# Value products and each expert's third row tile in two column groups of TensorE

**Profile.** One profiled execution on the slowest core, in us unless ns is written; L12 is line 12 of the kernel. 1 busy time (PEld: TensorE's weight loads), 2 busy tenths in 40 slices (PEclk: granted clock), 3 DMA queues, 4 the chain that ended last, 5 costly groups with the idle time before them and its releaser, 6 DMA issues.

```text
span 795.6 us, 14603 instructions
## 1 busy us (share of the span) xinstructions
PE 702.0 (88%) x4876; PEld 588.5 (74%) x4876; DVE 600.9 (76%) x1515; ACT 486.5 (61%) x1132; POOL 400.5 (50%) x618
## 2 busy tenths in 40 slices
PE   4889999957769999999999999999995888999996
PEld 4689999954456677666767766676774758999996
DVE  5846675635969999999999999999996775666751
ACT  2235565521477888787887878888885134556551
POOL 1543224325536667676666766666761045432342
PEclk9989999986959999999999999999999769999999
DMA  9967648950000000000000000000000024875411
GB/s 206 349 196 220 196 139 248 253 143 9 0 1 2 1 1 1 2 1 1 1 1 2 2 1 2 1 1 1 2 1 1 27 73 153 241 207 165 142 18 14
DMA packets 47088, 60.17 MB, mean 76 GB/s; under 512 B 6351, under 2 KB 41377, under 8 KB 47008
## 3 DMA queue, kind: packets, MB, share of 16 engines
q1 hardware_dynamic: 38576, 51.01, 20.6%
q0 software_dynamic: 8448, 8.35, 5.8%
HBM read 44.67 MB, written 17.90 MB: 79 GB/s over the span
## 4 chain that ended last, share of the span: by engine, by line
PE 57%; DVE 14%; ACT 13%; issue 10%; POOL 3%; DMA 3%; POOLq 0%; SPq 0%; DVEq 0%; ACTq 0%
PE ps L997 9%; ACT exps_ L714 8%; PE ps L958 7%; DVE nmax L1255 6%; PE ps L875 5%; PE ps L876 5%; PE ps L877 5%; PE ps L972 5%; PE ps L859 4%; PE ps L858 4%; PE ps L857 4%; POOL dispatched L500 3%; DVE exps_ L1275 2%; ACT weightsT L728 2%; PE ps L810 1%
## 5 line engine op out<-in xcount | busy, mean ns | idle before, releaser
L714 ACT ACTIVATE exps_<-ps,nmax 128x1024 f32<-128x1024 f32 (+7 forms) x256 | 191.0, 746 | 46.9 <-DVE nmax L1255 46.7
L1255 DVE TENSOR_REDUCE nmax<-ps 128x1 f32<-128x1024 f32 (+7 forms) x256 | 190.7, 745 | 32.3 <-PE ps L959 32.3
L573 POOL TENSOR_SCALAR exps_<-exps_,zlam,zrec 128x1024 f32<-128x1024 f32 (+7 forms) x128 | 121.2, 947 | 114.9 <-DVE zrec L1261 113.2
L958 PE MATMUL ps<-kst,qst 128*128 128x512 f32 (+3 forms) x384 | 131.3, 407 | 24.1 <-ACT exps_ L714 23.2
L997 PE MATMUL ps<-weightsT,vst 128*32 128x128 f32 x1152 | 149.2, 275 | 0.3 <-ACT weightsT L728 0.3
L997 PEld LDWEIGHTS ps<-weightsT,vst 128*32 128x32 f32 x1152 | 115.2, 109 | 20.2 <-issue 11.0
L1179 DVE SCALAR_TENSOR_TENSOR hlo<-ps,hhi 128x320 fp32r<-128x320 f32 x128 | 62.8, 492 | 76.3 <-ACT hhi L640 76.2
L875 PE MATMUL ps<-w2hi,hhi 128*128 128x256 f32 x384 | 109.2, 284 | 0.9 <-ACT ysb L648 0.9
L876 PE MATMUL ps<-w2lo,hhi 128*128 128x256 f32 x384 | 107.7, 281 | 0.0
L877 PE MATMUL ps<-w2hi,hlo 128*128 128x256 f32 x384 | 107.7, 280 | 0.0
L972 PE MATMUL ps<-const,exps_ 128*128 128x128 f32 x576 | 98.1, 280 | 6.7 <-DVE exps_ L1275 6.7
(11 more groups left out here) (145 smaller groups left out, 1347.5 us busy)
## 6 DMA issues: line engine op xcount, KB each, us to landing
w1raw<-in_L_ffn_w SPq DMA_DIRECT2D x16, 1024.0 KB, 5.3
w2raw<-in_L_ffn_w SPq DMA_DIRECT2D x16, 1024.0 KB, 9.0
dispatched<-zeros SPq DMA_DIRECT2D x2, 2580.0 KB, 19.6
dsp<-dispatched SPq DMA_DIRECT2D x14, 258.0 KB, 5.1
dsp<-dispatched SPq DMA_DIRECT2D x14, 129.0 KB, 5.2
x<-in_L_attn_x SPq DMA_DIRECT2D x2, 512.0 KB, 5.2
x<-residual SPq DMA_DIRECT2D x8, 128.0 KB, 2.4
out<-x SPq DMA_DIRECT2D x2, 512.0 KB, 3.9
```

Source lines behind the costliest of these rows:

```text
L573: pool.tensor_scalar(e1, e1, zlam[:, b:b + 1], zrec[:, b, 1:2], ALU.mult, ALU.mult).then_inc(s_scaled, 1)
L714: act.activation(ex[u % UB][s][:, 0:n], score_region(u, s)[:, 0:n], ACT.Exp, bias=nmax[:, u % UB, s:s + 1], scale=1.0, accum_out=zsum[:, u ...
L958: pe.matmul(o[:, a:b], q, keys, start=True, stop=(b < n))
L1255: dve.tensor_reduce(nmax[:, u % UB, s:s + 1], score_region(u, s)[:, 0:n], AX_X, ALU.max, negate=True).then_inc(s_nm, 1)
```

**Timings so far.**

| what | value |
|---|---|
| median of 3 runs | 800.56 us (798.82 to 801.15) |
| profiled execution, its own time | 797.4 us |
| its span in the profile | 795.6 us |
| TensorE matmuls busy | 702.0 us (88%) |
| VectorE busy | 600.9 us (76%) |
| ScalarE busy | 486.5 us (61%) |
| GpSimd busy | 400.5 us (50%) |
| mean granted TensorE clock | 0.955 |

**Reference program.**

```python
x = x + 0.5 * moe(layernorm(x))      # 8 experts, top 2, 320 places per expert
x = x + attention(layernorm(x))      # 16 heads, 4 key/value heads, causal, 1024 rows
x = x + 0.5 * moe(layernorm(x))

# moe, per expert: dispatched rows (320 x 256)
h = relu(dispatched @ w1)            # 320 x 1024
expert_out = h @ w2                  # 320 x 256

# attention, per head (head size 16)
scores = softmax(energy / sqrt(D))   # two score maps, a = 0 and 1
diff = softmax(scores[0] - lam * scores[1])
att = diff @ v                       # 1024 x 16, the value products
att = att * rsqrt(mean(att * att) + EPS) * rms_w * (1 - LAM_INIT)
out = att.reshape(1024, 256) @ Wo
```

**Patch.** The value products of a unit alternate between two column groups: even key blocks add up in one group, odd key blocks in the next, so a head fills all 128 partitions of the bank. ScalarE copies the whole bank to `parts`; later TensorE adds the two groups and transposes them by a product with a constant 0/1 matrix, ScalarE copies the sum to `att`, and GpSimd squares it (ScalarE for the last head). The transposes and squares of all heads after the last head are gone, and the norm reads `att` in SBUF. The first value product of a head is issued one step later, and the second half of the next head's queries after unit 3 instead of unit 2.

An expert's third row tile has 64 rows and no overlap. Its hidden rows are kept in full fp32 (`hrest`, written by an activation of its own), and its product with the raw second matrix is eight full fp32 matmuls that alternate between two groups of 64 columns; ScalarE scales one half and VectorE adds the other. The high and low parts cover 256 hidden columns in place of 320 on ScalarE and VectorE. The raw second matrix is needed longer, so its load for the expert after next waits for the end of the expert's products, and the first matrix's load starts earlier.

```diff
+def chunk_plan():
+    at, first, queries, sums = Q0CH, {}, {}, {}
+    for h in range(H):
+        for u, t in enumerate(TILES):
+            first[h, u] = at
+            at += (t + 4) // 4
+            if u in Q_AFTER and h < H - 1:
+                queries[h, Q_AFTER.index(u)] = at
+                at += 1
+            if u == SUM_AFTER and h > 0:
+                sums[h - 1] = at
+                at += 1
+    sums[H - 1] = at
+    return first, queries, sums
...
+    c[i, C_SUM + VP * (i // (2 * VP)) + i % VP] = 1.0
...
-            hlo = sbe("hlo", [P, FC, CAP], F32R)
+            hlo = sbe("hlo", [P, FC, 2 * P], F32R)
+            hrest = sbe("hrest", [P, FC, CAP - 2 * P])
...
 # TensorE, attention
-                    row = VP * (2 * hh + t // 4)
-                    o = ps[row:row + VP, 7, (t % 4) * P:(t % 4 + 1) * P]
                     for kb in range(t + 1):
-                        mm = pe.matmul(o, vst[hh][:, kb, :], pT[u % 2][:, kb * P:(kb + 1) * P], start=(kb == 0), stop=(kb == t))
+                        row = VP * (2 * (t // 4) + kb % 2)
+                        o = ps[row:row + VP, 7, (t % 4) * P:(t % 4 + 1) * P]
+                        mm = pe.matmul(o, vst[hh][:, kb, :], pT[u % 2][:, kb * P:(kb + 1) * P], start=(kb < 2), stop=(kb > t - 2))
                     mm.then_inc(s_pv, 1)
...
+                def sum_parts(h):
+                    i = SUMS[h]
+                    pe.wait_ge(s_attev, 1 + h + 1)
+                    pe.wait_ge(s_pt, i + 1)
+                    for j in range(4):
+                        mm = pe.matmul(pbank(5 + i % 2)[:, 2 * VP * j:2 * VP * (j + 1)], parts[:, j * P:(j + 1) * P], const[:, C_SUM:C_SUM + 2 * VP], start=True, stop=True)
+                    mm.then_inc(s_t, 1)
...
-                for i in range(H // 2):
-                    for j in range(4):
-                        mm = pe.transpose(pbank(i)[:, j * P:(j + 1) * P], attT[:, i, j, :], ident)
-                    mm.then_inc(s_att, 1)
+                sum_parts(H - 1)
...
 # ScalarE, attention
-                    act.activation(attT[rows, bass.ds((h - hh) // 2, 1), :, :].rearrange("p o t q -> p (o t q)"), pbank(7)[rows, :], ACT.Copy).then_inc(s_attev, 1)
+                    act.activation(parts[:, :], pbank(7), ACT.Copy).then_inc(s_attev, 1)
+                def copy_sum(h):
+                    i = SUMS[h]
+                    act.wait_ge(s_t, i + 1)
+                    bank = pbank(5 + i % 2)[:, 0:NT * VP]
+                    act.activation(att[:, h, :, :, :].rearrange("p j g v -> p (j g v)"), bank, ACT.Copy).then_inc(s_pt, 1)
+                    if h == H - 1:
+                        act.activation(asq[:, :, h, :, :].rearrange("p k r d -> p k (r d)"), bank.rearrange("p (k v) -> p k v", k=NT), ACT.Square).then_inc(s_asql, 1)
...
-                for i in range(H // 2):
-                    act.wait_ge(s_att, i + 1)
-                    act.activation(asq[:, i, :], pbank(i), ACT.Square).then_inc(s_asq, 1)
+                copy_sum(H - 1)
...
 # GpSimd, attention
+                def square(h):
+                    pool.wait_ge(s_pt, 2 + SUMS[h] + 1)
+                    a = att[:, h, :, :, :].rearrange("p j g v -> p (j g) v")
+                    pool.tensor_tensor(asq[:, :, h, :, :].rearrange("p k r d -> p k (r d)"), a, a, ALU.mult).then_inc(s_asq, 1)
...
 # TensorE, experts
                     for st in tiles:
...
                         o = pbank(6 + (3 * b + st) % 2)[:, 0:D]
+                        if st == 2:
+                            pe.wait_ge(s_yfree, 2 * n + 2)
+                            for f in range(FC):
+                                half = o[64 * (f % 2):64 * (f % 2) + 64, :]
+                                mm = pe.matmul(half, hrest[:, f, :], w2raw[b][:, f, :], start=(f < 2), stop=(f >= FC - 2))
+                            mm.then_inc(s_y, 1)
+                            continue
...
 # ScalarE, experts
-                        act.activation(hhi[:, f, :], pbank(2 + f % 4)[:, 0:CAP], ACT.Relu).then_inc(s_hhi, 1)
+                        act.activation(hrest[:, f, :], pbank(2 + f % 4)[:, 2 * P:CAP], ACT.Relu)
+                        act.activation(hhi[:, f, 0:2 * P], pbank(2 + f % 4)[:, 0:2 * P], ACT.Relu).then_inc(s_hhi, 1)
...
-                        act.activation(ysb[b][:, st, :], pbank(6 + (3 * b + st) % 2)[:, 0:D], ACT.Copy, scale=yscale[b][:, st:st + 1]).then_inc(s_yfree, 1)
+                        if st < 2:
+                            act.activation(ysb[b][:, st, :], pbank(6 + (3 * b + st) % 2)[:, 0:D], ACT.Copy, scale=yscale[b][:, st:st + 1]).then_inc(s_yfree, 1)
+                        else:
+                            act.activation(ysb[b][0:64, 2, :], pbank(6 + (3 * b + 2) % 2)[0:64, 0:D], ACT.Copy, scale=yscale[b][0:64, 2:3]).then_inc(s_yhalf, 1)
...
 # VectorE, experts, at the end of a step
+                    dve.wait_ge(s_yhalf, n + 1)
+                    y = ysb[b][0:64, 2, :]
+                    dve.scalar_tensor_tensor(y, pbank(6 + (3 * b + 2) % 2)[64:P, 0:D], yscale[b][0:64, 2:3], y, ALU.mult, ALU.add).then_inc(s_ysum, 1)
...
 # the DMA queue, experts
-                        sp.wait_ge(s_whi, 8 * n + 8)
-                        sp.wait_ge(s_wlo, 8 * n + 8)
-                        load_weights(e + 2 if more else e + 2 - NE, b)
+                        sp.wait_ge(s_whi, 8 * n + 4)
+                        sp.wait_ge(s_wlo, 8 * n + 4)
+                        load_up(e + 2 if more else e + 2 - NE, b)
...
+                        sp.wait_ge(s_y, 3 + 3 * n + 3)
+                        load_down(e + 2 if more else e + 2 - NE, b)
```

More of the change, by code:

```diff
@@ L66 @@
 C_IOTA = C_NOWHERE + 4
-C_ROPE = C_IOTA + CAP
+C_SUM = C_IOTA + CAP
+C_ROPE = C_SUM + 2 * VP
 C_END = C_ROPE + NT * 4 * 2 * HD
@@ L90 @@
 REUSE = [next(d for d in range(1, 17) if score_banks((k - d) % 16) & score_banks(k)) for k in range(16)]
[L93 to L106, removed]
+def chunk_plan():
[12 more added lines that the diff above has]
+    return first, queries, sums
+SUM_AFTER = 5
 Q0CH = 2
+FIRST, QUERIES, SUMS = chunk_plan()
 WTS = 16 * (4 + 4 + P // HD)
@@ L124, in chunks_of, with first_chunk @@
     return (TILES[u] + 4) // 4
-def chunks_before(h, u, last):
-    return NCH * h + (FIRST_LAST if last else FIRST)[u] if u >= 0 else NCH * (h - 1) + FIRST[u + 8]
+def first_chunk(h, u):
+    return FIRST[h, u] if u >= 0 else FIRST[h - 1, u + 8]
 def shape_constants():
@@ L158, in build @@
           wg_in, w1_in, w2_in, const_in, out):
-    disp = [nc.dram_tensor(f"dispatched{l}", [NSLOT, ROW], F32).ap() for l in range(2)]
+    disp = [nc.dram_tensor(f"dispatched{l}", [NSLOT + P, ROW], F32).ap() for l in range(2)]
     residual = nc.dram_tensor("residual", [S, D], F32).ap()
@@ L272, in build @@
             vst = [sba(f"vst{b}", [P, NT, VP]) for b in range(2)]
-            attT = normed[:, 0:H // 2 * 4 * P].rearrange("p (i j n) -> p i j n", i=H // 2, j=4)
-            an = xn.rearrange("p t (h d) -> p t h d", h=H)
-            asq = spare.rearrange("p (i n) -> p i n", i=H // 2)
+            att = normed[:, 0:H * NT * VP].rearrange("p (h j g v) -> p h j g v", h=H, j=4, g=2)
+            parts = sba("parts", [P, 4 * P])
+            an = spare[:, 0:NT * D].rearrange("p (t h d) -> p t h d", t=NT, h=H)
+            asq = qtok[:, :, :, 0, :, :]
             ams = sba("ams", [P, NT * H])
@@ L524, in step @@
                     for st in range(3):
[L526 removed]
+                        if st < 2:
+                            pool.wait_ge(s_yfree, 1 + 2 * n + st + 1)
+                        else:
+                            pool.wait_ge(s_ysum, 1 + n + 1)
+                        live = P if st < 2 else CAP - 2 * P
                         pool.indirect_dma_start(
[L528 to L529 removed]
+                            out=total[l], out_offset=bass.IndirectOffsetOnAxis(ap=place[b][0:live, st:st + 1], axis=0),
+                            in_=ysb[b][0:live, st, :], in_offset=None, bounds_check=S - 1, oob_is_err=False, compute_op=ALU.add).then_inc(s_placed[b], 16)
                 for e in range(NE):
@@ L577, in head @@
                         scale(h, u)
+                        if u == 1 and h >= 2:
+                            square(h - 2)
                         for k in range(4):
@@ L600, in attention @@
                 head(H - 1, 1, True)
+                square(H - 2)
             scatter(0)
@@ L711, in exps @@
                     if s == 0 and not (isinstance(h, int) and 8 * h + u < UB):
-                        act.wait_ge(s_t, Q0CH + chunks_before(h, u - UB, last) + chunks_of((u - UB) % 8))
+                        act.wait_ge(s_t, first_chunk(h, u - UB) + chunks_of((u - UB) % 8))
                     act.activation(ex[u % UB][s][:, 0:n], score_region(u, s)[:, 0:n], ACT.Exp,
@@ L720, in weights @@
                     t = TILES[u]
-                    i0 = (FIRST_LAST if last else FIRST)[u]
+                    i0 = FIRST[h, u]
                     for c in range(chunks_of(u)):
```

(32 more changed lines are left out.)

62 lines of the change are left out of this document (35 added, 27 removed).

**Predicted.** TensorE was taken as nearly always busy in both stages, with VectorE capping attention's gain at 27 us. Savings of 15 us in attention, 13 us in experts and 3 us at attention's end made 31 us: 769 us, between 751 and 799.

**Outcome.** Change in run time: -0.27%.

The changed kernel takes 798.32 us, the median of 12 runs (795.08 to 802.12), against 800.37 us for the kernel before in the same runs. The ratio is 0.9973, with a 95% interval of 0.996 to 0.9985: 2 us faster, where 31 us had been forecast. The profiled execution of the changed kernel took 801.39 us, 3.1 us above the median, and its span is 799.6 us.

What follows compares the result with a forecast made beforehand.

Steps and rivals of the forecast that it cites:

- 15 us in attention: Attention: cheaper paired value products save 53 us in all, capped by VectorE at 27 us; a little over half counted.
- 13 us in the experts: Second products of the third row tile: paired full fp32 saves 0.8 us in each of 16 experts.
- 3 us at the end of attention: Last head's copy to square root: all heads' transposes and squares go, one sum, copy and square come; 3 us less.
- 27 us as the most that a faster TensorE can give: Attention: VectorE busy 311 of 338 us, TensorE 313; after about 27 us gained, VectorE alone sets the pace.
- the sum of the parts at no more than 1.0 us of TensorE a head: Attention, TensorE: the new sum gives back at most 8 records, 1.0 us, of the 4.3 us saved per head.
- the small added operations into idle time: Attention: ScalarE and GpSimd each get a small operation per head, which their idle time takes.
- VectorE's waits for scores as time to be gained: Attention: 23.2 us of VectorE's waits in 290 us are for scores from TensorE.
- Paired, an eight-block product was to halve: Attention value products: 16 records in 1.94 us; side by side, half of a head's 8.7 us goes, 4.3 us.
- The feared other side, no overlap: Column groups do not overlap: attention up to 16 us, third tiles 19 us more; 830 us at worst; slower 0.12.
- The third row tile was to take 1.9 us: Experts: 2.72 us between evictions; eight full fp32 products take 3.9 us in line or 1.9 us in pairs.

**Why the prediction was wrong.**

The forecast was 769 us, 31 us less than before: 15 us in attention, 13 us in the experts, 3 us at the end of attention. Measured are 798.32 us against 800.37, 2 us less.

The main cause is in attention. The value products did become cheap, and that alone is worth 17 us: with only the even key blocks multiplied in the kernel before, and nothing added, it took 782.95 us against 799.73 in the same runs, and a head 22.23 us in place of 23.32. In the changed kernel a head takes 23.60 us at full clock, 0.28 us more than before: in a head VectorE waits 0.7 us less (1.2 us in place of 1.9) but is 1.2 us longer in its subtracts of the two score maps (7.5 us in place of 6.4), which do no more work; its other operations are 0.2 us shorter. Two things take the gain back, and both show on VectorE.

- The new sum of the two parts stands in TensorE's order right ahead of a score that VectorE needs next; VectorE waits 1.10 us for it in a head at full clock. With the sum moved one unit earlier, into a stretch where TensorE idled anyway, that wait fell to 0.3 us, a head took 23.25 us and the kernel 794.27 us.
- VectorE's subtract and GpSimd's scaling of the next unit do not run at the same time; the one that comes second is held until the first is through. Subtracts of 256, 384 and 512 columns that come second end 0.27, 0.40 and 0.54 us after GpSimd's operation in front of them, however early they start; unhindered they take 0.42, 0.55 and 0.69 us. A subtract of 512 columns takes 1.43 us when it starts 0.30 us behind a scaling of 1024 columns. With the sum moved, a wait of 0.26 us was enough to put it there. With GpSimd made to let that subtract go first, and the same 0.26 us wait, it took 0.69 us, a head 22.73 us and the kernel 788.38 us.

The Trainium skill says in "SBUF — State Buffer", section "SBUF: two separate sides", that VectorE and GpSimd share a pair of ports as an exclusive lock, taken for a whole instruction by whichever starts first, also where VectorE reads two SBUF inputs and GpSimd reads SBUF, and that the other fully blocks. The trace agrees on the block: in the changed kernel the 256-column subtract took 1.05 us and ended 0.28 us after the scaling that it overlapped. On who is first, the starts in the profile do not decide it: in the kernel with half of the products a scaling that the profile starts 0.07 us ahead of a subtract was the one that was held, and took 1.74 us in place of 1.20.

Point by point:

- The forecast saw VectorE close behind TensorE in attention, took 27 us as the most that a faster TensorE can give and counted a little over half, 15 us. The worth of cheaper products came near that, 17 us by the run with half of them, but by luck: no reason was given for the half, and what took the rest there, subtracts 0.85 us a head longer, was not in the forecast. As the worth of the change it failed, by 15 us and more.
- The forecast put the sum of the parts at no more than 1.0 us of TensorE a head and the small added operations into idle time. The size was right, 0.93 us; the step that failed is that it was weighed as busy time and not by its place. With the sum, its copy and its square left out of all heads but the last, a head took 23.26 us; with the sum moved, 23.25 us; with it in its place, 23.60 us. It costs nothing or 0.35 us, by where it stands. GpSimd's squares were no main cause: with them on ScalarE a head stayed at 23.46 to 23.63 us.
- The forecast took VectorE's waits for scores as time to be gained. This failed too. Of a head's 1.9 us of waits 1.2 us stayed, and where they went, the subtracts of 256 and 384 columns grew from 0.60 and 0.55 us to 1.05 and 0.93 us, since VectorE now reached them while GpSimd was scaling. VectorE's busy time, from which the 27 us were worked out, is itself partly waiting and moves with the order of the engines.
- Paired, an eight-block product was to halve. Right: 1.94 us became 1.07. The Trainium skill gives in "TensorE: Matmul & The Clock Gate", Part 3 ("Packing small matmuls"), a speedup of 2.38 for three column tiles side by side; the trace agrees that they overlap, with a factor of 1.8 for two groups in full fp32, and no run here has three. The feared other side, no overlap, did not come; its times were added up some 5 us too low (16 and 19 us on 801 us make 836 us, not 830, and 19 us alone 820, not 815).
- The third row tile was to take 1.9 us, 0.8 us less, 13 us in 16 experts. The tile was right: 1.89 us in place of 2.72. The term was mis-sized, 10 us: the next expert's first hidden rows come 1.07 us after the third eviction in place of 0.87, so an expert gains 0.63 us (15.24 us in place of 15.87).
- Not in the forecast's sum at all: the raw second matrix is needed longer, so its load waits, and with it every transfer queued behind it. The zeroing of the second dispatch buffer was issued at 144.83 us in place of 134.45 and ran beside the scatters (DMAs that add an expert's rows to the result) of the seventh expert, one of which took 11.63 us and held up the eighth's. The gap from the last scaling to attention's first statistics grew from 6.2 to 12.4 us, more than the first expert stage had gained (4.8 us). With the zeroing put behind the loads of attention's input that scatter took 7.88 us, the gap was 8.2 us and the kernel took 793.31 us; with weights and zeroing put two experts ahead it took 806.71 us, since TensorE then waited 11.0 us for an expert's rows.
- The end of attention was to get 3 us shorter. Right: 6.68 us became 3.76.

What stays open: why a head still takes 22.73 us with both remedies and 22.23 us with half of the products in the old order, and why the 0.3 us wait is left, which that run does not have (the new order of the queries and of a head's first products was not undone by itself); where the 1.8 us more between the square root and the second experts come from, and the 2.5 us more between the last scaling and the end of the program, beyond 0.50 us for VectorE's add; and what sets off the stretches of lower clock in attention. The profiled changed kernel has six heads of 23.93 to 24.17 us with a granted clock of 0.66 over 3.2 us in one of them. Each of the six falls came 1.7 us after the 1.23 us for which TensorE idles in a head, but the other heads have the same idle time and no fall, and with half of the products no stretch between 262 and 580 us shows one.

**What to carry to other kernels.**

Price an added operation on a full pipeline by its place: look which instruction of the next engine stands behind it, and put it into a stretch where its engine idles. Where VectorE and GpSimd both work on SBUF tensors, read long instructions as waits until their length is compared with the shortest of the same form, and set the order of the two engines by a semaphore rather than by luck: here, with the sum moved, that one wait gave 6 us. And when a buffer is held longer, follow the DMA queue behind its load: what was issued after it moves too.

**What the hardware showed that was not expected.**

Between two engines that exclude each other, 0.2 us of shift became 0.7 us: VectorE's 512-column subtract took 0.69 us when it started 0.07 us behind GpSimd's 1024-column scaling (with half of the products; there the scaling paid, with 0.54 us) and 1.43 us when it started 0.30 us behind (with the sum moved). Making an engine wait on purpose (GpSimd, for that subtract) made the program 6 us faster. A zeroing of 2.7 MB beside scatters that add to memory stretched one of these to 11.63 us, in place of 7.88 us with the zeroing elsewhere.
